# A two-layer attention kernel: tiles transposed in fp32r form, and softmax steps moved between slots

## The chip, the cores and the metric

The kernel runs on one core of one Trainium2 chip. The metric is device time in microseconds (us), the median over runs; lower is better.

## The reference, cut to what matters

The input `x` has 16 images of 256 channels and 32 x 32 = 1024 tokens. Two attention layers follow each other on each image; the output is the second layer's.

```python
# layer 0: four heads of width 64, softmax over the keys
qkv = xt @ Wp.T + bp;  q, k, v = split(qkv.reshape(B, N, 4, 192))
attn = softmax(einsum('bihd,bjhd->bijh', q, k) * 64**-0.5, axis=2)
x = (einsum('bijh,bjhd->bihd', attn, v).reshape(B, N, 256) @ Wo.T + bo + xt)
# layer 1: group norm (8 groups), then one head of width 256
q, k, v = split(einsum('oc,bchw->bohw', qkv_w, group_norm(x)))
attn = softmax(einsum('bnc,bcm->bnm', q, k) * 256**-0.5)
out = x + einsum('oc,bchw->bohw', proj_w, attn @ v) + proj_b
```

## The kernel before

**Precision.** Each float32 operand of a large product is split into an upper part, written by ScalarE (ACT) as fp32r, and a lower part, the difference, written by VectorE (DVE) or GpSimd (POOL). A product is then two or three fp32r products on TensorE (PE). An fp32r product leaves one matmul record in the trace; a plain float32 product leaves two.

**Tiles and units.** Scores are worked on in tiles of 128 queries by 1024 keys. Four tiles make a unit (512 queries). An image has eight units of layer 0 (called `("H", head, half)`) and two of layer 1 (`("L", 0, half)`), so 40 tiles, and the 16 images have 640.

**Slots.** Each engine runs the same list of slots in its own order; nothing but semaphores ties them. There is a prologue, then 15 passes of a body of 40 slots, then a last part. A body begins with the last three layer-0 units of one image, goes on with the first five layer-0 units of the next, and ends with the two layer-1 units. In a slot `s` PE does, in this order: the value products of tile `s - 2`; the transposes of tile position `s` (two columns of 128 keys of all four tiles of the unit, so eight 128 x 128 transposes); a fill (a projection, named in `SCHEDULE`) if the slot has one; the scores of the tile six slots ahead (`LEAD`). The next part's first tiles are the last six scores of a body (`NEXT_TILES`).

**The rest of a slot.** ACT copies the two transposed banks as upper parts (`pt_hi`), takes the exponential of the score of the slot before (`probs`, with the row sum `den`), and then the upper part of the fill and the slot's tasks. DVE takes the maximum of the score of the slot before (`negmax`), the reciprocal of the sum of the score of two slots before (`rden`), the two lower parts `pt_lo`, a finished unit's result from `acc` (`take_result`), then the lower part of the fill and the tasks. POOL multiplies `probs` by `rden` (`norm_done`) and has some lower parts.

**What makes PE wait.** Scores and fills alternate between two PSUM buffers (`ring`): a score waits until the exponential two entries before it is done, a fill's successor until the fill's lower part is done. Transposes alternate between two banks (`tbank`): each waits for the lower part two before it. The first transposes of a unit wait until POOL has multiplied the unit's fourth tile.

**Around the end of a body.** The score of a body's last slot (the tile `("H", 3, 0)`, number 1) has its maximum and exponential in slot 0 of the next body. There the fill `K0` and the next score follow on PE, and that score needs the buffer which this exponential frees. The last slot also has the value products of three tiles and `take_result` of a layer-1 unit.

The identity matrix `ident` and `probs` are float32, and so are the transposes.

Of the kernel before, what the change touches and what calls it, by code (L numbers as in the profile page):

```python
# [27 lines left out]
F32R = mybir.dt.float32r  # L28
ALU = mybir.AluOpType
# [3 lines left out]
P = 128  # L33
# [101 lines left out]

def softmax_tile(kind, s):

    if s == 0:
        return None if kind == PRO else (*NEXT_TILES[-1], 0)
    return SLOTS[kind][s - 1]["score"]  # L140


def norm_tile(kind, s):

    if s == 0:
        return None if kind == PRO else (*NEXT_TILES[-2], 0)
    return softmax_tile(kind, s - 1)


def softmax_order(kind):  # L150
    return [t for t in (softmax_tile(kind, s) for s in range(len(SLOTS[kind]))) if t]


def norm_order(kind):
    return [t for t in (norm_tile(kind, s) for s in range(len(SLOTS[kind]))) if t]

# [91 lines left out]
def build_program(nc, x, Wp, bp, Wo, bo, norm_w, norm_b, qkv_w, proj_w, proj_b, out):  # L248
# [4 lines left out]
    with ctx:  # L253
# [5 lines left out]


        x_stage = sb("x_stage", [P, HW])
        resid = sb("resid", [P, CC, HW])
# [5 lines left out]
        v_st = sb("v_st", [P, HEADS, JT, 2 * D], F32R)  # L268
        probs = sb("probs", [P, 2 * IT, HW])
        pt_hi = sb("pt_hi", [P, 4, HALF], F32R)  # L270
# [18 lines left out]
        ident = sb("ident", [P, P])  # L289
        gmean = sb("gmean", [P, P])  # L290

        negmax = sb("negmax", [P, 2 * IT])
# [168 lines left out]
        def pe_part(pe, kind, n):  # L461
# [10 lines left out]
            def take_ring(key):  # L472

                i = ring_keys.index(key)
                if i >= 2:
                    old, previous = ring_keys[i - 2], False
                elif kind == PRO:
                    return ring[at.ring_buffer(key)]
                else:
                    old, previous = ORDER["ring_full"][BODY][i - 2], True  # L480
                if isinstance(old, str):
                    pe.wait_ge(lo_done, at.of("lo_done", old))
                elif previous and old[:2] == NEXT_TILES[-1]:
                    pe.wait_ge(exp_done, at.of("exp_done", (*old[:2], 0)))
                else:
                    pe.wait_ge(exp_done, at.of("exp_done", old, previous))
                return ring[at.ring_buffer(key)]
# [119 lines left out]
            def transposes(s):  # L607
                u, it, _ = slots[s]["tile"]
                if it == 0:

                    pe.wait_ge(norm_done, at.of_tile("norm_done", (u, IT - 1, 0)))
                for u, jt in jts(slots, s):

                    i = ORDER["t_full"][kind].index((u, jt))
                    if i >= 2 or kind != PRO:
                        pe.wait_ge(tlo_done, at.base("t_full") + i - 1)
                    for q in range(IT):
                        last = nc.tensor.transpose(tbank[jt % 2][:, q * P:(q + 1) * P],  # L618
                                                   probs[:, buf(u, q), jt * P:(jt + 1) * P], ident[:, :])
                    last.then_inc(t_full, 1)  # L620
# [62 lines left out]
        def act_part(act, kind, n):  # L683
# [7 lines left out]
            def exponent(tile):  # L691
                u, it, _ = tile
                act.wait_ge(max_done, at.of("max_done", tile))

                free_probs(act, at, tile)
                b = buf(u, it)
                nc.scalar.activation(probs[:, b, :], ring[ring_of(at, tile)][:, :], ACT.Exp, bias=negmax[:, b:b + 1],  # L697
                                     accum_out=den[:, b:b + 1]).then_inc(exp_done, 1)

            def fill_hi(name):  # L700
                src = ring[at.ring_buffer(name)]
                act.wait_ge(ring_full, at.of("ring_full", name))
                if name in ("w0", "w1"):
                    cc = int(name[1])
# [107 lines left out]
            for s, sl in enumerate(slots):  # L812
# [13 lines left out]
                for u in done if last_slot else []:  # L826
                    take_lower(u)
                tile = softmax_tile(kind, s)
                if tile:
                    exponent(tile)  # L830
                if sl["fill"] and sl["fill"] not in NO_HI:
                    fill_hi(sl["fill"])
                for name in stage_tasks(sl, kind, n):
                    task(name)


        def dve_part(dve, kind, n):
# [88 lines left out]
            def take_result(u):  # L926
# [9 lines left out]
                else:  # L936
# [5 lines left out]
                    last.then_inc(acc_done, 1)  # L942

            for s, sl in enumerate(slots):
                tile = softmax_tile(kind, s)
                if tile:
                    b = buf(*tile[:2])
                    dve.wait_ge(ring_full, ring_value(at, tile))
                    nc.vector.tensor_reduce(negmax[:, b:b + 1], ring[ring_of(at, tile)][:, :], axis=AX.X, op=ALU.max,  # L949
                                            negate=True).then_inc(max_done, 1)  # L950
                tile = norm_tile(kind, s)
                if tile:
                    b = buf(*tile[:2])
                    dve.wait_ge(exp_done, at.of_tile("exp_done", tile))
                    nc.vector.reciprocal(rden[:, b:b + 1], den[:, b:b + 1]).then_inc(rden_done, 1)  # L955
                done = finished(slots, s)
                urgent = s + 1 < len(slots) and any(
                    slots[v]["tile"][0][0] == "L" for v in value_slots(slots, s + 1)) or ("H", 3, 1) in done
                for u in done if urgent else []:
                    take_result(u)  # L960
                if sl["stat"]:
                    take_stat(sl["stat"])
                if sl["tile"]:
                    for u, jt in jts(slots, s):

                        i = ORDER["t_full"][kind].index((u, jt))
                        dve.wait_ge(thi_done, at.base("t_full") + i + 1)
                        lower(pt_lo[:, jt % 4, :], tbank[jt % 2][:, :], pt_hi[:, jt % 4, :]).then_inc(tlo_done, 1)
                for u in [] if urgent else done:
                    take_result(u)  # L970
                if sl["fill"]:
                    fill_lo(sl["fill"])
                for name in stage_tasks(sl, kind, n):
                    task(name)


        def pool_part(pool, kind, n):
# [15 lines left out]
            for s, sl in enumerate(slots):  # L993
                tile = norm_tile(kind, s)
                if tile:
                    b = buf(*tile[:2])
# [24 lines left out]
        def ring_back(at, key):  # L1021
# [4 lines left out]
            return min(found)  # L1026

        def ring_value(at, tile):

            if tile in ORDER["ring_full"][at.kind]:  # L1030
                return at.of("ring_full", tile)
            return at.of("ring_full", (tile[0], tile[1], 1), previous=True)

        def ring_of(at, tile):
            if tile in ORDER["ring_full"][at.kind]:
                return at.ring_buffer(tile)
            first = 0 if at.kind == PRO else len(ORDER["ring_full"][PRO])
            return (first - 1 - at.back("ring_full", (tile[0], tile[1], 1))) % 2

# [71 lines left out]
```

## Time and profile before

| | |
|---|---|
| median of 3 runs | 2987.33 us (2986.51 to 2987.96) |
| the profiled execution's own time | 2984.7 us |
| its span, first to last instruction | 2983.0 us |
| mean granted TensorE clock | 0.992 of full speed |
| PE busy with matmuls | 2817.7 us, 94% of the span |
| DVE, ACT, POOL busy | 2004.4 us (67%), 1806.7 us (61%), 1467.3 us (49%) |

The profile is one execution. A matmul's record covers its way through the array, and the next one starts long before the record ends; what a stream of matmuls costs is read from the distance of their starts (the step), not from the record's length. A row of the timeline gives start and length in us, and in brackets how long the engine had been idle before it and what ended that. Rows of like instructions are merged, with their count.

### The profile page before, as it was taken

The numbers are of one execution on the slowest core, as the hardware profiler recorded it, in microseconds if no ns is written. First come the engines' busy times: TensorE is split into PE (matmuls) and PEld (weight loads), VectorE is DVE, ScalarE is ACT, GpSimd is POOL, SyncE is SP. The second block draws the span as 40 slices with busy tenths as digits, with TensorE's granted clock in tenths as the row PEclk, the third lists the DMA queues.
The fourth block names the chain that finished last, engine by engine and source line by source line (L and its number), as shares of the span: only waits on it lengthen the run. The fifth ranks groups of instructions, "written<-read, shape, count | busy, mean of one in ns | idle before, by whom it ended". The sixth has DMA issues, their size and how long they took to land.

```text
span 2983.0 us, 48869 instructions
## 1 busy us (share of the span) xinstructions
PE 2817.7 (94%) x15460; PEld 2365.7 (79%) x15460; DVE 2004.4 (67%) x3128; ACT 1806.7 (61%) x3146; POOL 1467.3 (49%) x825
## 2 busy tenths in 40 slices
PE   6899999999999999999999999999999999999978
PEld 5778787787887888878888877878778888788867
DVE  3776766767667576675866757676675766757653
ACT  3775665656657475665756657566575665657552
POOL 2654545554455454554545545454554545545432
PEclk9999999999999999999999999999999999999999
DMA  3220212102121011211202112021210212102000
GB/s 96 52 59 15 55 40 69 40 15 54 40 69 40 23 50 37 69 40 34 56 26 62 40 51 58 15 55 40 69 40 16 54 40 69 40 27 57 17 29 15
DMA packets 45931, 131.80 MB, mean 44 GB/s; under 512 B 8752, under 2 KB 10800, under 8 KB 45616
## 3 DMA queue, kind: packets, MB, share of 16 engines
q1 hardware_dynamic: 45616, 127.96, 16.4%
q8 instruction: 154, 2.52, 0.3%
q14 instruction: 161, 1.32, 0.1%
HBM read 35.66 MB, written 16.78 MB: 18 GB/s over the span
## 4 chain that ended last, share of the span: by engine, by line
issue 45%; POOL 37%; PE 13%; DVE 2%; DMA 1%; ACT 1%; POOLq 1%; SPq 1%; DVEq 0%; ACTq 0%
POOL probs L998 34%; PE ring L468 7%; PE tbank L618 2%; PE acc L468 2%; POOL chan_lo L1018 2%; POOL og_lo L1018 1%; PE acc L652 1%; PE acc L650 1%; DVE negmax L949 1%; POOLq L997 1%; DVE pt_lo L844 0%; DMA k_ll<-k_ll 0%; POOL rstd L1007 0%; DMA q_st<-o_f 0%; ACT pt_hi L689 0%
## 5 line engine op out<-in xcount | busy, mean ns | idle before, releaser
L998 POOL TENSOR_TENSOR probs<-probs,rden 128x1024 f32<-128x1024 f32 x640 | 1219.2, 1906 | 1264.0 <-DVE rden L955 1263.1
L689 ACT ACTIVATE pt_hi<-tbank 128x512 fp32r<-128x512 f32 x1280 | 699.0, 596 | 733.0 <-PE tbank L618 729.7
L844 DVE TENSOR_TENSOR pt_lo<-tbank,pt_hi 128x512 fp32r<-128x512 f32 x1280 | 819.6, 682 | 323.9 <-ACT pt_hi L689 318.4
L949 DVE TENSOR_REDUCE negmax<-ring 128x1 f32<-128x1024 f32 x640 | 778.7, 1217 | 143.9 <-PE ring L468 122.2
L697 ACT ACTIVATE probs<-ring,negmax 128x1024 f32<-128x1024 f32 x640 | 717.3, 1121 | 99.5 <-DVE negmax L949 90.6
L618 PE MATMUL tbank<-ident,probs 128*128 128x128 f32 x5120 | 682.5, 275 | 75.0 <-DVE pt_lo L844 43.8
L618 PEld LDWEIGHTS tbank<-ident,probs 128*128 128x128 f32 x5120 | 593.4, 142 | 192.7 <-DVE pt_lo L844 100.8
L468 PE MATMUL ring<-k_hh,q_st 128*128 128x512 f32 x1024 | 435.1, 425 | 37.3 <-ACT probs L697 32.6
L468 PE MATMUL ring<-k_ll,q_st 128*128 128x512 f32 x1024 | 403.6, 394 | 0.0
L652 PE MATMUL acc<-pt_lo,v_st 128*128 128x512 f32 x1024 | 402.5, 393 | 0.0
L650 PE MATMUL acc<-pt_hi,v_st 128*128 128x512 f32 x1024 | 400.5, 391 | 0.0
L468 PEld LDWEIGHTS ring<-k_hh,q_st 128*128 128x128 f32 x1024 | 193.9, 189 | 77.7 <-ACT probs L697 40.6
L650 PEld LDWEIGHTS acc<-pt_hi,v_st 128*128 128x128 f32 x1024 | 192.6, 188 | 42.1
L652 PEld LDWEIGHTS acc<-pt_lo,v_st 128*128 128x128 f32 x1024 | 192.4, 188 | 42.1 <-DVE pt_lo L844 0.2
L468 PEld LDWEIGHTS ring<-k_ll,q_st 128*128 128x128 f32 x1024 | 194.9, 190 | 26.4
L468 PE MATMUL ring<-chan_hi,og_hi 128*128 128x512 f32 x512 | 207.8, 406 | 0.0
L468 PE MATMUL acc<-pt_hi,v_hi 128*128 128x512 f32 x512 | 201.2, 393 | 0.6 <-DVE resid L940 0.6
L468 PE MATMUL ring<-chan_lo,og_hi 128*128 128x512 f32 x512 | 200.0, 391 | 0.0
L468 PE MATMUL ring<-chan_hi,og_lo 128*128 128x512 f32 x512 | 199.5, 390 | 0.0
L468 PE MATMUL acc<-pt_hi,v_lo 128*128 128x512 f32 x512 | 199.3, 389 | 0.0
L468 PE MATMUL acc<-pt_lo,v_hi 128*128 128x512 f32 x512 | 158.7, 391 | 0.0
L1018 POOL TENSOR_TENSOR chan_lo<-x_stage,chan_hi 128x1024 fp32r<-128x1024 f32 x47 | 111.7, 2376 | 93.7 <-ACT chan_hi L689 93.7
(104 smaller groups left out, 3493.6 us busy)
## 6 DMA issues: line engine op xcount, KB each, us to landing
k_hh<-k_hh SPq DMA_DIRECT2D x96, 256.0 KB, 2.9
k_ll<-k_ll SPq DMA_DIRECT2D x96, 256.0 KB, 4.3
resid<-in_x_dram SPq DMA_DIRECT2D x32, 512.0 KB, 4.2
out_dram<-resid SPq DMA_DIRECT2D x64, 256.0 KB, 2.1
x_stage<-in_x_dram SPq DMA_DIRECT2D x31, 512.0 KB, 3.3
q_st<-q_st SPq DMA_DIRECT2D x32, 256.0 KB, 3.6
q_st<-o_f SPq DMA_DIRECT2D x32, 256.0 KB, 3.8
q_st<-x_stage SPq DMA_DIRECT2D x32, 256.0 KB, 3.3
```

Of the source, the lines that this page charges most:

```text
L468: last = nc.tensor.matmul(dst, lhs, rhs, start=start and i == 0, stop=stop and i == len(terms) - 1)
L618: last = nc.tensor.transpose(tbank[jt % 2][:, q * P:(q + 1) * P], probs[:, buf(u, q), jt * P:(jt + 1) * P], ident[:, :])
L650: nc.tensor.matmul(acc[u[2]][:, :], v, hi, start=first, stop=False)
L652: last = nc.tensor.matmul(acc[u[2]][:, :], v, lo, start=False, stop=final)
L689: return nc.scalar.activation(dst, src, ACT.Identity, **kw)
L697: nc.scalar.activation(probs[:, b, :], ring[ring_of(at, tile)][:, :], ACT.Exp, bias=negmax[:, b:b + 1], accum_out=den[:, b:b + 1]).then_in ...
L844: return nc.vector.tensor_tensor(dst, src, hi.bitcast(F32), ALU.subtract)
L949: nc.vector.tensor_reduce(negmax[:, b:b + 1], ring[ring_of(at, tile)][:, :], axis=AX.X, op=ALU.max, negate=True).then_inc(max_done, 1)
L997: pool.wait_ge(rden_done, at.of("rden_done", tile))
L998: pool.tensor_tensor(probs[:, b, :], probs[:, b, :], rden[:, b:b + 1].to_broadcast([P, HW]), ALU.mult).then_inc(norm_done, 1)
L1018: pool.tensor_tensor(lo[:, cc, cols], src, hi[:, cc, cols].bitcast(F32), ALU.subtract).then_inc(split_lo, 1)
```

## The change

It has three parts.

1. `probs` gets a second name `probs_word` at the same address with type fp32r, the identity a copy `ident_word` of that type (one ACT instruction in the prologue, in the fill `w0`), and the eight transposes of a slot read these and write `tbank` as fp32r. The transposes of the weights in the prologue stay float32.
2. The score of a part's last slot gets its maximum (DVE, after the lower parts and ahead of `take_result`) and its exponential (ACT, at the end) in that same slot. The helpers `ring_value` and `ring_of` for a score left over from the part before go.
3. The reciprocal of a unit's fourth tile goes from the slot after its exponential to the end of the exponential's own slot on DVE (behind the fill and the tasks), and POOL's multiplication of it into that slot, ahead of POOL's tasks there. Reciprocals of the two tiles left over from the part before are both in slot 0.

```diff
-def softmax_tile(kind, s):
+def softmax_tiles(kind, s):
     if s == 0:
-        return None if kind == PRO else (*NEXT_TILES[-1], 0)
-    return SLOTS[kind][s - 1]["score"]
+        return []
+    last = [SLOTS[kind][s]["score"]] if s == len(SLOTS[kind]) - 1 else []
+    return [t for t in [SLOTS[kind][s - 1]["score"]] + last if t]

-def norm_tile(kind, s):
+def norm_tiles(kind, s, late):
+    if late:
+        return [t for t in softmax_tiles(kind, s) if t[1] == IT - 1]
     if s == 0:
-        return None if kind == PRO else (*NEXT_TILES[-2], 0)
-    return softmax_tile(kind, s - 1)
+        return [] if kind == PRO else [(*t, 0) for t in NEXT_TILES[-2:]]
+    return [t for t in softmax_tiles(kind, s - 1) if t[1] != IT - 1]
...
+        probs_at = (nc.sbuf_base + 31) // 32 * 32
+        probs = sb("probs", [P, 2 * IT, HW])
+        probs_word = nc.alloc_sbuf_tensor_at("probs_word", [P, 2 * IT, HW], F32R, offset=probs_at)
...
+        ident_word = sb("ident_word", [P, P], F32R)
...
                     for q in range(IT):
-                        last = nc.tensor.transpose(tbank[jt % 2][:, q * P:(q + 1) * P],
-                                                   probs[:, buf(u, q), jt * P:(jt + 1) * P], ident[:, :])
+                        last = nc.tensor.transpose(tbank[jt % 2][:, q * P:(q + 1) * P].bitcast(F32R),
+                                                   probs_word[:, buf(u, q), jt * P:(jt + 1) * P], ident_word[:, :])
...
+                if name == "w0":
+                    upper(ident_word[:, :], ident[:, :])
...
-                tile = softmax_tile(kind, s)
-                if tile:
+                for tile in softmax_tiles(kind, s)[:1]:
                     exponent(tile)
                 if sl["fill"] and sl["fill"] not in NO_HI:
                     fill_hi(sl["fill"])
                 for name in stage_tasks(sl, kind, n):
                     task(name)
+                for tile in softmax_tiles(kind, s)[1:]:
+                    exponent(tile)
...
             for s, sl in enumerate(slots):
...
+                for tile in softmax_tiles(kind, s)[:1]:
+                    maximum(tile)
+                for tile in norm_tiles(kind, s, False):
+                    reciprocal(tile)
...
+                for tile in softmax_tiles(kind, s)[1:]:
+                    maximum(tile)
                 for u in [] if urgent else done:
                     take_result(u)
                 if sl["fill"]:
                     fill_lo(sl["fill"])
                 for name in stage_tasks(sl, kind, n):
                     task(name)
+                for tile in norm_tiles(kind, s, True):
+                    reciprocal(tile)
...
-                tile = norm_tile(kind, s)
-                if tile:
+                for tile in norm_tiles(kind, s, False) + norm_tiles(kind, s, True):
```

## Rows read from the trace of the kernel before

**Rows 1.** The page: span, and part 1, busy time of each engine.

```profile
span 2983.0 us, 48869 instructions
PE 2817.7 (94%) x15460; PEld 2365.7 (79%) x15460; DVE 2004.4 (67%) x3128; ACT 1806.7 (61%) x3146; POOL 1467.3 (49%) x825
```

**Rows 2.** Waits of PE: total us, times, longest.

```profile
PE ring L468 <- ACT probs L697: 33.2, 19, 2.6
PE tbank L618 <- POOL probs L998: 31.0, 38, 1.8
```

**Rows 3.** Groups by form: busy us, mean ns of one, idle before.

```profile
L618 PE MATMUL tbank<-ident,probs 128*128 128x128 f32 x5120 | 682.5, 275 | 75.0 <-DVE pt_lo L844 43.8 <-POOL probs L998 31.0
L468 PE MATMUL ring<-probs 128*128 128x256 f32 x16 | 5.4, 513 | 2.0 <-DVE mhalf L863 2.0
```

**Rows 4.** Timeline of PE: starts in three streams of matmuls.

```profile
1002.03 1.04 PE L618 MATMUL tbank<-ident,probs 128*128 128x128 f32 x8
...
1003.37 0.39 PE L468 MATMUL ring<-chan_hi,og_lo 128*128 128x512 f32 x1
...
1005.41 0.39 PE L468 MATMUL ring<-chan_hi,og_lo 128*128 128x512 f32 x1
...
1077.03 0.28 PE L468 MATMUL ring<-wp_hi,chan_hi 128*128 128x256 f32 x1
...
1079.42 0.28 PE L468 MATMUL ring<-wp_hi,chan_lo 128*128 128x256 f32 x1
```

**Rows 5.** Timeline of weight loads (PEld): a pair of transposes, a pair of products.

```profile
28.02 0.14 PEld L548 LDWEIGHTS ring<-ident,probs 128*128 128x128 f32 x1 [0.27 <-DVE k_ll L847]
28.08 0.14 PEld L548 LDWEIGHTS ring<-ident,probs 128*128 128x128 f32 x1
...
1002.79 0.19 PEld L468 LDWEIGHTS ring<-chan_hi,og_hi 128*128 128x128 f32 x1
1002.90 0.19 PEld L468 LDWEIGHTS ring<-chan_lo,og_hi 128*128 128x128 f32 x1
```

**Rows 6.** Timeline of slots 0 to 2: the first body, then the sixth.

```profile
130.62 0.33 PE L618 MATMUL tbank<-ident,probs 128*128 128x128 f32 x1 [1.82 <-POOL probs L998]
...
141.85 0.27 PE L618 MATMUL tbank<-ident,probs 128*128 128x128 f32 x1
...
1038.27 1.03 PE L618 MATMUL tbank<-ident,probs 128*128 128x128 f32 x8
...
1041.45 1.23 DVE L949 TENSOR_REDUCE negmax<-ring 128x1 f32<-128x1024 f32 x1 [1.57 <-issue]
...
1044.32 0.50 PE L468 MATMUL ring<-k_hh,q_st 128*128 128x512 f32 x1 [2.28 <-ACT probs L697]
...
1052.54 1.03 PE L618 MATMUL tbank<-ident,probs 128*128 128x128 f32 x8
```

**Rows 7.** Timeline of the sixth body, slots 10 to 15: DVE and PE.

```profile
1081.99 1.22 DVE L949 TENSOR_REDUCE negmax<-ring 128x1 f32<-128x1024 f32 x1
...
1084.38 1.22 DVE L949 TENSOR_REDUCE negmax<-ring 128x1 f32<-128x1024 f32 x1
...
1087.77 1.09 PE L618 MATMUL tbank<-ident,probs 128*128 128x128 f32 x8 [0.74 <-POOL probs L998]
...
1091.61 0.75 DVE L934 SCALAR_TENSOR_TENSOR o_f<-acc,bias,o_f 64x512 f32<-64x512 f32 x1
...
1095.98 1.22 DVE L949 TENSOR_REDUCE negmax<-ring 128x1 f32<-128x1024 f32 x1
...
1096.08 1.04 PE L618 MATMUL tbank<-ident,probs 128*128 128x128 f32 x8
```

**Rows 8.** Windows (length, busy PE, PEld, DVE, ACT, POOL): layer-1 slot; slots 10-14.

```profile
1159.30:1163.80 4.50, 4.50 (x25) 3.84 (x24) 2.56 (x5) 2.18 (x4) 1.90 (x1) 1.00 0.00 0
1081.40:1096.10 14.70, 13.96 (x82) 11.53 (x81) 13.60 (x25) 12.06 (x23) 10.83 (x7) 1.00 0.01 2
```

**Rows 9.** Timeline of PE, sixth body: the transposes of slot 22.

```profile
1130.61 1.25 PE L618 MATMUL tbank<-ident,probs 128*128 128x128 f32 x8 [1.75 <-DVE pt_lo L844]
```

More of the change, by code:

```diff
@@ L133, in ring_order @@
     return out
-def softmax_tile(kind, s):
+def softmax_tiles(kind, s):
     if s == 0:
-        return None if kind == PRO else (*NEXT_TILES[-1], 0)
-    return SLOTS[kind][s - 1]["score"]
-def norm_tile(kind, s):
+        return []
[4 more added lines that the diff above has]
+        return [t for t in softmax_tiles(kind, s) if t[1] == IT - 1]
     if s == 0:
-        return None if kind == PRO else (*NEXT_TILES[-2], 0)
-    return softmax_tile(kind, s - 1)
+        return [] if kind == PRO else [(*t, 0) for t in NEXT_TILES[-2:]]
+    return [t for t in softmax_tiles(kind, s - 1) if t[1] != IT - 1]
 def softmax_order(kind):
-    return [t for t in (softmax_tile(kind, s) for s in range(len(SLOTS[kind]))) if t]
+    return [t for s in range(len(SLOTS[kind])) for t in softmax_tiles(kind, s)]
 def norm_order(kind):
-    return [t for t in (norm_tile(kind, s) for s in range(len(SLOTS[kind]))) if t]
+    return [t for s in range(len(SLOTS[kind])) for late in (False, True) for t in norm_tiles(kind, s, late)]
 def per_slot(kind, of):
@@ L268, in build_program @@
         v_st = sb("v_st", [P, HEADS, JT, 2 * D], F32R)
-        probs = sb("probs", [P, 2 * IT, HW])
         pt_hi = sb("pt_hi", [P, 4, HALF], F32R)
@@ L482, in take_ring @@
                     pe.wait_ge(lo_done, at.of("lo_done", old))
-                elif previous and old[:2] == NEXT_TILES[-1]:
-                    pe.wait_ge(exp_done, at.of("exp_done", (*old[:2], 0)))
                 else:
@@ L696, in exponent @@
                 b = buf(u, it)
-                nc.scalar.activation(probs[:, b, :], ring[ring_of(at, tile)][:, :], ACT.Exp, bias=negmax[:, b:b + 1],
+                nc.scalar.activation(probs[:, b, :], ring[at.ring_buffer(tile)][:, :], ACT.Exp, bias=negmax[:, b:b + 1],
                                      accum_out=den[:, b:b + 1]).then_inc(exp_done, 1)
@@ L942, in take_result, with maximum, reciprocal @@
                     last.then_inc(acc_done, 1)
-            for s, sl in enumerate(slots):
-                tile = softmax_tile(kind, s)
-                if tile:
[L947 to L950, printed above, removed]
-                tile = norm_tile(kind, s)
[L952 to L955, printed above, removed]
+            def maximum(tile):
+                b = buf(*tile[:2])
+                dve.wait_ge(ring_full, at.of("ring_full", tile))
+                nc.vector.tensor_reduce(negmax[:, b:b + 1], ring[at.ring_buffer(tile)][:, :], axis=AX.X, op=ALU.max,
+                                        negate=True).then_inc(max_done, 1)
+            def reciprocal(tile):
+                b = buf(*tile[:2])
+                dve.wait_ge(exp_done, at.of_tile("exp_done", tile))
+                nc.vector.reciprocal(rden[:, b:b + 1], den[:, b:b + 1]).then_inc(rden_done, 1)
+            for s, sl in enumerate(slots):
+                for tile in softmax_tiles(kind, s)[:1]:
+                    maximum(tile)
+                for tile in norm_tiles(kind, s, False):
+                    reciprocal(tile)
                 done = finished(slots, s)
@@ L993, in pool_part @@
             for s, sl in enumerate(slots):
-                tile = norm_tile(kind, s)
-                if tile:
+                for tile in norm_tiles(kind, s, False) + norm_tiles(kind, s, True):
                     b = buf(*tile[:2])
@@ L1026, in ring_back @@
             return min(found)
[L1028 to L1038, printed above, removed]
         def free_probs(act, at, tile):
```

## The prediction

> **What bounds the kernel now.** I read the page first: PE has matmuls in flight for 94% of the span, the next engine, DVE, is busy for 67% [rows 1]. So PE's own work sets most of the time. A share over the whole run hides two things, so I went on to the waits, to the steps of the matmul streams, and to windows of single slots.
>
> The steps [rows 4]: eight transposes take 1.04 us with one record's length of 0.27 in it, so (1.04 - 0.27)/7 = 0.109 us each, and the mean record of 275 ns [rows 3] is latency that overlaps. Products of fp32r with 512 columns start (1005.41 - 1003.37)/9 = 0.227 us apart, those with 256 columns (1079.42 - 1077.03)/20 = 0.120. From these two: 0.42 ns a column and some 12 ns that don't shrink. The float32 transposes, 128 columns in 109 ns, pay about twice that per column.
>
> With these steps PE needs 4 x 0.227 + 8 x 0.109 + 4 x 0.227 = 2.69 us in a plain layer-0 slot and 4.51 in a slot with a layer-1 unit's scores (12 products) or value products (12, against 4). In the windows [rows 8] the layer-1 slot is full for PE (4.50 of 4.50) with DVE at 2.56. In slots 10 to 14 PE has 13.96 of 14.70 and DVE 13.60: there the two engines are nearly level. DVE's cycle in such a slot is 1084.38 - 1081.99 = 2.39 us [rows 7].
>
> PE's waits that the change addresses are few: 31.0 us until POOL has multiplied the fourth tile, 33.2 us until an exponential frees a score buffer [rows 2].
>
> **Part 1, the transposes.** 16 images x 40 slots x 8 = 5120 of them [rows 3]. No fp32r transpose is in the trace. Lower bound of its step: the line through the fp32r products, 120 - 128 x 0.42 = 66 ns. Upper bound: the 120 ns of the 256-column products, in case loading the weights and not streaming sets that step. For the loads [rows 5]: two loads for transposes start 28.08 - 28.02 = 0.06 us apart, two for products 0.11. If the transposing load keeps its 60 ns and the 12 ns that don't shrink come on top, the step is 72; the starts are given to 10 ns, so I take 75. That saves 34 ns each, 8 x 34 = 0.27 us a slot, where PE alone sets the slot.
>
> Against it stands a rule. Rows show product loads 110 ns apart and transposing loads 60 [rows 5]. The Trainium skill, page "TensorE: Matmul & The Clock Gate", section "LDWEIGHTS (loading the stationary operand)", gives a load as its columns over 1.2 GHz whatever the data, 107 ns for 128. By that rule, an estimate from the page, no form of transpose steps below 107 ns and part 1 brings nothing; the trace agrees for products and not for float32 transposes, and no run here has yet shown the fp32r ones.
>
> Where the saving counts, by slot of the body:
> - Slots 27 to 39 (13 slots): PE-bound, DVE has 4.50 - 2.56 = 1.94 us of slack. 13 x 0.27 x 15 bodies = 53 us.
> - Slots 8, 9, 16 to 19, 23 to 26 (10 slots): fills or neighbours of fills, 5 us or so of PE work; the fill's lower part holds DVE into the next slot, so a part is lost. I take three quarters: 10 x 0.27 x 0.75 x 15 = 30 us (bounds 0 and 41).
> - Slots 20 to 22: PE waits 1.75 us for a lower part [rows 9], which hangs on the group norm's chain through ACT, DVE and POOL. Faster transposes wait longer. Nothing.
> - Slots 2 to 7 and 10 to 15: under part 3.
>
> **Part 2, the last slot's score.** At a body's start the maximum comes 1041.45 - 1038.27 = 3.2 us after the transposes, behind `take_result` and 1.57 us of issue, and the score of slot 0 stands still for 2.28 us [rows 6]. In the last slot DVE is free while PE does that score's successors, a tile's 12 value products (2.7 us); the maximum takes 1.22, so `take_result`, queued behind it, is not late, and the exponential follows in time. All of the 33.2 us [rows 2] should go. What is late next is the fill `K0`'s lower part, which gates the second fill; the first body, where the trace has no such ring wait, still takes 141.85 - 130.62 = 11.23 us for slots 0 and 1, against 1052.54 - 1038.27 = 14.27 in the sixth [rows 6]. That difference is more than 33.2/15 = 2.2 us a body, so the term holds: 33 us, and I give slots 0 and 1 no saving from the transposes.
>
> **Part 3, the fourth tile's reciprocal.** In slot 12 the transposes start after 0.74 us of waiting for POOL [rows 7]; the reciprocal is taken in slot 11 behind that slot's maximum. Taken at the end of slot 10 it is some 1.3 us earlier, and the wait goes. What is late next is DVE. From its maximum at 1081.99 five slots of 2.39 us, one `take_result` of 0.75, and two late reciprocals that wait up to 0.1 us each for the exponential give 1081.99 + 11.95 + 0.75 + 0.2 = 1094.9 for the maximum now at 1095.98 [rows 7]. Faster transposes make PE's need 8 x 0.227 + 8 x 0.075 = 2.42 us a slot, under DVE's 2.39 + 0.75/4, so DVE sets this stretch. The transposes of slot 15 now end at 1096.08 + 8 x 0.109 = 1096.95; their second half must wait for the lower part that ends at 1094.9, and would end at 1094.9 + 4 x 0.075 = 1095.2. Gain 1.7 us. Slots 2 to 7 have the same pattern: 2 x 1.7 x 15 = 51 us (bounds: the waits alone, 31.0 [rows 2], and 2 x (0.74 + 6 x 0.27) x 15 = 71 if DVE didn't bind).
>
> What the added wait costs: queued behind the late reciprocal are the next slot's maximum and lower parts, and for these wait ACT's exponential and PE's transposes. In the 23 slots of part 1 DVE's slack hides it; in the two stretches it is in the sum. Without that cover, at an exponential that ends 0.5 us after the lower parts, it would be 4 x 0.5 x 15 = 30 us. POOL's multiplication moves ahead of POOL's tasks in every fourth slot, 1.9 us [rows 8]; the only task with a load behind it there, `y0` in slot 34, is needed three slots (13 us) later. No DMA moves. The identity's copy is one instruction, under DVE's 1.22 us for eight times its elements, once.
>
> **The sum.** Prologue and last part: 40 slots, 40 x 0.27 = 11 us at most; with DVE binding in part of them and some waits removed, 10. Together 53 + 30 + 33 + 51 + 10 = 177 us. The profiled execution took 2984.7 us (span 2983.0 [rows 1] and 1.7 around it); 2984.7 - 177 = 2808. The median of the runs is 2.6 us above the profiled one, so 2810.
>
> **Rivals.**
> 1. The transposes don't get faster: the fp32r load costs what product loads cost. For it: every fp32r load in the trace is one of those, 110 ns apart [rows 5]. Against: the transposing loads differ from them already. At 109 ns, parts 2 and 3 alone: 33 + 31 = 64, so 2984.7 - 64 + 2.6 = 2923. At 120 ns, 11 ns x 8 x 37 slots (all but 20 to 22) x 16 = 52 comes back: 2975, still 0.4% faster.
> 2. Slower: a transpose is taken apart into two passes, as a plain float32 product is (16 records for the 8 products of the prologue [rows 3]). At 2 x 109 = 218 ns it adds 109 x 8 x 37 x 16 = 516 us: 2923 + 516 = 3440. It decides from 64 us / (8 x 37 x 16) = 13.5 ns above today's step, 122 ns, just above my upper bound. Against it: the float32 transposes leave one record each, and fp32r products too.
> 3. The streams reach their lower bound, 66 ns: 43 ns saved, 0.34 us a slot. 66 + 39 + 33 + 52 + 12 = 202: 2785. This is my forecast with a better price.
> 4. DVE binds more than I count: no gain from the ten slots and only the waits in the two stretches, 177 - 30 - 20 = 127: 2860.
>
> **Chances.** Forecast with rivals 3 and 4 (step 60 to 95 ns): 0.68, own range 2765 to 2865. Unchanged step, 2923: 0.18. Step near 120, 2975: 0.09, of which 0.02 ends within 0.2% (2981 to 2993, about what a measurement of this kernel tells from no change). Two passes: 0.05. So faster 0.93, same 0.02, slower 0.05. The range takes the first two: 2760 to 2935, which leaves 0.14 out.
>
> **What would show it.** Right: eight transposes in about 0.27 + 7 x 0.075 = 0.80 us; layer-1 slots 4.24 us apart; no wait of PE's ring on ACT's exponential at a body's start, and a wait on `K0`'s lower part in its place; PE's waits on POOL near nothing, those on `pt_lo` longer; DVE nearly without idle time in slots 2 to 7 and 10 to 15. Wrong: a record stream still 0.109 us apart; layer-1 slots still 4.52; or maxima further apart than 2.39 us in the plain slots because the late reciprocal waits for the exponential.

## The result, and the profile after

The changed kernel takes 2900.5 us (median of 4 runs) against 2987.6: ratio 0.9709, 95% interval 0.9692 to 0.9726. It gains 87 us where 177 were forecast.

The page after the change, span and busy time of each engine:

```profile
span 2897.5 us, 48870 instructions
PE 2753.6 (95%) x15460; PEld 2275.5 (79%) x15460; DVE 2017.0 (70%) x3128; ACT 1814.6 (63%) x3147; POOL 1463.5 (51%) x825
```

Against [rows 1], PE's busy time falls by 64 us only. The waits of PE (total us, times, longest):

```profile
PE tbank L622 <- DVE pt_lo L851: 49.0, 45, 2.8
PE ring L474 <- DVE k_ll L854: 16.1, 15, 1.2
PE tbank L622 <- POOL probs L1012: 12.0, 35, 1.9
...
PE ring L474 <- ACT probs L701: 5.4, 6, 1.5
PE ring L474 <- DMA q_st<-o_f: 4.2, 2, 3.3
```

Both waits of [rows 2] shrank, 33.2 to 5.4 and 31.0 to 12.0 us, and a wait on `K0`'s lower part stands at every body's start. So the moved steps did what they were moved for. To see where the rest went, I took the start of each slot's transposes in both traces and averaged each slot's length over the 15 bodies (us):

| slots | before | after | x 15 | forecast |
|---|---|---|---|---|
| 0, 1 | 13.18 | 11.50 | -25 | -33 |
| 2 to 6 | 14.87 | 14.09 | -12 | -51 with 10 to 14 |
| 7 to 9 | 13.97 | 13.99 | 0 | -30 with 15 to 19 and 23 to 26 |
| 10 to 14 | 14.68 | 13.96 | -11 | above |
| 15 to 19 | 25.74 | 24.93 | -12 | above |
| 20 to 22 | 14.54 | 15.70 | +17 | 0 |
| 23 to 26 | 18.32 | 18.07 | -4 | above |
| 27 to 39 | 66.30 | 64.30 | -30 | -53 |

Prologue and last part give 9 of 10. (The forecast counted slots 7 and 15 with the two stretches; here they stand with their neighbours.) Three places miss by most: the PE-bound slots, the two stretches of slots 2 to 6 and 10 to 14, and slots 20 to 22, which got slower. Slots 0 and 1 miss by less.

**PE-bound slots.** Timeline of PE after the change, two layer-1 slots of the seventh body:

```profile
1304.20 0.79 PE L622 MATMUL tbank<-ident_word,probs_word 128*128 128x128 f32 x8
1304.82 0.47 PE L474 MATMUL ring<-chan_hi,og_hi 128*128 128x512 f32 x1
1305.13 0.39 PE L474 MATMUL ring<-chan_lo,og_hi 128*128 128x512 f32 x1
...
1308.56 0.79 PE L622 MATMUL tbank<-ident_word,probs_word 128*128 128x128 f32 x8
```

and of its weight loads (PEld), the second and the eighth of these eight transposes and the first product behind them:

```profile
1304.20 0.14 PEld L622 LDWEIGHTS tbank<-ident_word,probs_word 128*128 128x128 f32 x1
...
1304.70 0.14 PEld L622 LDWEIGHTS tbank<-ident_word,probs_word 128*128 128x128 f32 x1
1304.79 0.19 PEld L474 LDWEIGHTS ring<-chan_hi,og_hi 128*128 128x128 f32 x1
```

The six steps from the second load to the eighth take 0.50 us, 83 ns each, not 75. The transposes themselves start 60 ns apart in the first two steps and 83 in the other five, so the eight starts span 0.54 us (1304.20 to 1304.74, from the same trace), against 0.76 before: 0.22 us less. Part of that is lost again behind them. The hand-over to the products got longer: the product behind the first one starts at 1305.13, 0.39 us after the last transpose, against 0.34 before (1002.79 to 1003.13). The products that follow start up to 4 ns further apart, some 15 ns in all. The layer-1 slot is 4.36 us long (1308.56 - 1304.20), against 4.525 before on the mean: 0.16 us saved, not 0.27.

**Slots 20 to 22.** Timeline of PE in slot 22, with three of the fill's twelve products:

```profile
1274.46 1.14 PE L622 MATMUL tbank<-ident_word,probs_word 128*128 128x128 f32 x8 [1.82 <-DVE pt_lo L851]
...
1275.82 0.39 PE L474 MATMUL ring<-chan_lo,a_hi 128*128 128x512 f32 x1
...
1278.06 0.63 PE L474 MATMUL ring<-chan_lo,a_hi 128*128 128x512 f32 x1
1278.49 0.63 PE L474 MATMUL ring<-chan_hi,a_lo 128*128 128x512 f32 x1
```

and windows there (length, busy PE, PEld, DVE, ACT, POOL, granted clock, DMA share, GB/s):

```profile
1270.00:1274.46 4.46, 2.57 (x14) 1.76 (x12) 3.29 (x6) 3.45 (x7) 4.46 (x3) 1.00 0.59 124
1274.46:1276.20 1.74, 1.67 (x11) 1.43 (x12) 1.74 (x3) 1.74 (x4) 1.74 (x2) 0.99 1.04 224
1276.20:1279.60 3.40, 3.40 (x10) 2.62 (x9) 1.84 (x4) 1.25 (x3) 2.92 (x2) 0.50 0.62 199
1279.70:1281.70 2.00, 2.00 (x10) 1.64 (x9) 0.53 (x1) 1.02 (x1) 0.00 (x0) 1.00 0.00 0
```

After PE stood still for 1.82 us the granted clock is 0.50 (1.2 GHz) in the third window, with PE full: the 512-column products step 0.43 us (1278.49 - 1278.06), not 0.227. That costs about 1.6 us, and slot 22 lasts 7.29 us in place of 5.69. The granted clock falls so in slot 22 of 11 of the 15 bodies; in the trace of before it does in none, though the wait there was 1.75 us [rows 9]. (Counted by length, slot 22 is over 6.5 us in 12 bodies after and in one before. In the twelfth, and in that one, the clock is 1.00, and PE stands still a second time, 0.79 and 0.67 us, for the landing of `K1`'s copies.)

**Slots 0 and 1.** Windows of the kernel before, with the same columns: slot 1 of the sixth body, slot 1 of the eighth, slot 22 of the sixth:

```profile
1045.38:1052.54 7.16, 7.16 (x30) 5.78 (x29) 3.90 (x6) 3.52 (x5) 1.90 (x1) 0.76 0.67 141
1410.54:1416.52 5.98, 5.72 (x29) 4.62 (x28) 3.93 (x6) 3.41 (x5) 1.90 (x1) 1.00 0.60 127
1130.61:1136.46 5.85, 5.85 (x28) 4.65 (x29) 4.14 (x7) 4.13 (x7) 4.66 (x3) 1.00 0.65 177
```

The kernel before has low clocks here: in five bodies the granted clock falls in slot 0 or 1 (0.76 over slot 1 of the sixth), after the change in one. In bodies at full clock slots 0 and 1 together go from some 13.1 to 11.3 us, 1.8 us a body. The wait on the exponential gives 28 us in the whole run, and the wait on `K0`'s lower part, which was 3.2 us before, takes 13 of them back.

**The two stretches.** Timeline of DVE, POOL and PE in slots 10 to 15, seventh body:

```profile
1227.40 1.21 DVE L954 TENSOR_REDUCE negmax<-ring 128x1 f32<-128x1024 f32 x1
...
1228.76 3.75 POOL L1012 TENSOR_TENSOR probs<-probs,rden 128x1024 f32<-128x1024 f32 x2 [0.52 <-DVE rden L960]
...
1229.88 0.16 DVE L960 RECIPROCAL rden<-den 128x1 f32<-128x1 f32 x1
...
1232.64 0.87 PE L622 MATMUL tbank<-ident_word,probs_word 128*128 128x128 f32 x8 [0.28 <-POOL probs L1012]
...
1233.83 1.29 DVE L851 TENSOR_TENSOR pt_lo<-tbank,pt_hi 128x512 fp32r<-128x512 f32 x2 [0.23 <-ACT pt_hi L693]
...
1240.98 1.23 DVE L954 TENSOR_REDUCE negmax<-ring 128x1 f32<-128x1024 f32 x1
```

The fourth tile's reciprocal comes early, at 1229.88, but POOL is still at the third tile's multiplication: the two run back to back until 1232.51, PE waits 0.28 us for it, and DVE then waits 0.23 us for ACT. From the maximum of slot 10 to that of slot 15 DVE needs 13.58 us (before 13.99 [rows 7]; 12.9 forecast).

### The profile page after: what moved, and what is told of

Its sections match the earlier page's. It is cut to its first block, busy times and chain, and to the rows that moved or that the text cites. A ratio compares the mean times of both kernels' runs of the same rounds, so it can differ in the third digit from the quotient of the medians.

```text
span 2897.5 us, 48870 instructions
## 1 busy us (share of the span) xinstructions
PE 2753.6 (95%) x15460; PEld 2275.5 (79%) x15460; DVE 2017.0 (70%) x3128; ACT 1814.6 (63%) x3147; POOL 1463.5 (51%) x825
## 4 chain that ended last, share of the span: by engine, by line
issue 45%; POOL 37%; PE 12%; DVE 2%; DMA 2%; ACT 1%; SPq 1%; POOLq 1%; DVEq 0%; ACTq 0%
POOL probs L1012 32%; PE ring L474 7%; POOL chan_lo L1032 3%; PE acc L474 2%; POOL og_lo L1032 2%; PE tbank L622 2%; PE acc L656 1%; PE acc L654 1%; DMA q_st<-o_f 1%; DVE pt_lo L851 1%; DMA k_ll<-k_ll 1%; POOLq L1011 0%; DVE negmax L954 0%; POOL rstd L1021 0%; SPq L389 0%
## 5 line engine op out<-in xcount | busy, mean ns | idle before, releaser
L622 PEld LDWEIGHTS tbank<-ident_word,probs_word 128*128 128x128 f32 x5120 | 505.0, 140 | 192.6 <-DVE pt_lo L851 111.2
L622 PE MATMUL tbank<-ident_word,probs_word 128*128 128x128 f32 x5120 | 542.7, 245 | 65.7 <-DVE pt_lo L851 49.0
L815 ACT ACTIVATE o_f<-acc 64x512 f32<-64x512 f32 x128 | 76.2, 595 | 106.4 <-PE acc L656 102.9
```

Of the source, the lines that this page charges most:

```text
L815: nc.scalar.activation(o_f[D * (h % 2):D * (h % 2) + D, h // 2, c * HALF:(c + 1) * HALF], acc[c][D:2 * D, :], ACT.Identity).then_inc(acc_l ...
```

## The experiments

Ratios are to the kernel before, run on the same chip, with 95% intervals; 0.001 is 3 us. Unless said otherwise a kernel is the changed one with one edit.

### The parts by themselves

`e1_form_alone` is the kernel before with the fp32r lines of the diff ahead of the prediction and no others, `e2_moves_alone` the changed kernel without them:

```diff
-nc.tensor.transpose(tbank[...].bitcast(F32R), probs_word[...], ident_word[:, :])
+nc.tensor.transpose(tbank[...], probs[...], ident[:, :])
```

`e3_no_late_reciprocal`:

```diff
 def norm_tiles(kind, s, late):
     if late:
-        return [t for t in softmax_tiles(kind, s) if t[1] == IT - 1]
+        return []
...
-    return [t for t in softmax_tiles(kind, s - 1) if t[1] != IT - 1]
+    return [t for t in softmax_tiles(kind, s - 1)]
```

> Kernel before with part 1 alone: the transposes in fp32r form, softmax steps where they were. Theory: an fp32r transpose steps 83 ns instead of 109, and the first product after eight of them starts 45 ns later, so a slot that PE sets gains 8 x 26 - 45 = 0.16 us; slots 27 to 39 give 30 us, the fills' slots 16, prologue and last part 9; slots 20 to 22 cost 17, because shorter transposes leave PE with less to do there and the granted clock falls to 0.5 in slot 22; the slots that wait for POOL give under 5. About 2987 - 41 = 2946 us (2935 to 2957), mean slot 22 near 6.9 us. Rival: the low clock comes from the moved softmax steps. Then no loss here: about 2929, slot 22 at 5.7.

> The changed kernel with float32 transposes: parts 2 and 3 alone. Theory: body boundary 25 us and the waits for POOL in slots 4, 6, 12, 14 some 20 us less, nothing elsewhere, slot 22 as before the change (5.8 us): about 2943 us (2933 to 2953). Rival (the low clock in slots 20 to 22 comes from the moved steps): 17 us of loss here, 2960, slot 22 near 6.9. By the prediction on record 33 + 31 = 64: 2923.

> The changed kernel with part 3 undone: every reciprocal in the slot after its exponential. Theory: POOL's two multiplications in slots 2 and 10 come back to back, so part 3 brings 1.3 us of an earlier reciprocal but little of it reaches PE; worth 10 to 25 us: 2910 to 2925, with PE's waits for POOL back at 45 us or more. By the prediction on record part 3 was worth 51: 2951.

Measured: e1 2953.4 us (0.9876, 0.9859 to 0.9892), e2 2947.5 (0.9855, 0.9839 to 0.9871), e3 2919.9 (0.9763, 0.9747 to 0.9780). So part 1 alone is worth 1.24% or 37 us; part 2 on top of it (0.9876 to 0.9763) 34, which the prediction had as 33; part 3 on top of both (0.9763 to 0.9709) 16. In e3 PE waits 31.8 us for POOL, not the 45 or more that were expected. Not all of the 34 us of part 2 are the wait's: in e1 the granted clock falls in slot 1 of nine bodies, in e3 of one, and by the lengths of these slots that is an estimated 10 us. In e1 slots 27 to 39 give 30 us and slots 20 to 22 lose 17, as expected; the clock falls in slot 22 of 11 bodies. But in e2 it does too, in 7 bodies, and 11 us are lost there. Neither part alone owns the low clock: my theory that the shorter transposes bring it was too narrow, and so was its rival. The change also gave `probs` another address; e2 keeps that, and its slots 27 to 39 take 66.31 us, as before.

### Is it PE's standing still that lowers the clock?

`e6_f32_in_three_slots` gives slots 20 to 22 the old transposes, `e7_scores_twice` gives PE more products there:

```diff
+                        if kind == BODY and s in (20, 21, 22):           # e6
+                            last = nc.tensor.transpose(tbank[...], probs[...], ident[:, :])
...
-                    for j in range(2):
+                    for j in list(range(2)) * times:                    # e7
...
-                    scores(sl["score"])
+                    scores(sl["score"], 2 if kind == BODY and s in (20, 21) else 1)
```

> The changed kernel with float32 transposes in slots 20 to 22 of the body alone. Theory (the short transposes leave PE too little work there, and the granted clock falls): the slower transposes make the kernel faster, slot 22 back near 5.8 us, 15 x 1.1 = 17 us less: about 2884 us (2880 to 2890). Rival (the fall does not come from the transposes): 15 x 3 x 0.16 = 7 us more at most, 2900 to 2907, slot 22 still near 6.9.

> The changed kernel with the four score products of slots 20 and 21 issued twice, with the same result: 0.9 us of work in each of two slots in which PE stands still for 0.9 and 1.8 us. Theory (the granted clock falls because PE stands still there): no fall, slot 22 at 5.7 us in nearly all bodies, 12 x 1.6 = 19 us less: about 2881 us (2876 to 2888) though there is more work. Rival (what falls is not set by that idle time): slot 22 still near 6.9 us, 2899 to 2920.

Measured: e6 2897.3 (0.9697, 0.9680 to 0.9713), the clock low in slot 22 of 6 bodies and the slot 6.46 us on the mean; e7 2886.5 (0.9656, 0.9640 to 0.9672), low in none, 5.78 on the mean. PE's timeline in e7, slot 22:

```profile
1268.88 1.14 PE L622 MATMUL tbank<-ident_word,probs_word 128*128 128x128 f32 x8 [0.91 <-DVE pt_lo L851]
...
1270.93 0.39 PE L474 MATMUL ring<-chan_lo,a_hi 128*128 128x512 f32 x1
1271.15 0.39 PE L474 MATMUL ring<-chan_hi,a_lo 128*128 128x512 f32 x1
```

The wait is 0.91 us, half of 1.82, the same products step 0.22 to 0.23 us, and a kernel with 120 more products is faster: 0.9656 against 0.9709, 16 us. So with these waits half filled the fall is gone; the later kernels with the same filling, e14 and e16, have none in slot 22 either. The wait's length does not decide alone: e6's time can't be told from the changed kernel's, and behind the same wait of 1.75 us, and with float32 transposes in these slots, the clock falls in no body before the change, in 6 in e6 and in 7 in e2, whose slots 15 to 21 are as long as before. Why stays open.

### Shortening the wait itself

`e8_m0_first` starts the group norm's chain sooner, `e10_both_halves_early` moves its second half as well:

```diff
+                first = ["m0"] if kind == BODY and "m0" in sl["do"] else []
+                for name in first:
+                    task(name)
                 if sl["fill"]:
                     fill_lo(sl["fill"])
...
-        19: ["m0", "h0"], 20: ["m1", "h1"]
+        19: ["m0", "m1", "h0", "h1"]                     # e10: and m1 in first
```

> The changed kernel with DVE's multiplication m0 in slot 19 ahead of K1's lower part instead of behind it. In the trace m0's inputs are there 2.5 us before it runs, and DVE stands still for 2.39 us ahead of that lower part. Theory: the group norm's chain, which sets slots 20 to 22, starts 2 us sooner; PE's waits on pt_lo (49 us) fall by 1.7 us a body, 25 us, and with the wait gone the clock does not fall, 17 us: about 2858 us (2848 to 2872). Rival (something else in these slots is as late, POOL's 2.37 us steps or the copies of q): 2885 to 2900.

> The changed kernel with both halves of the group norm's output in slot 19: m0 and m1 ahead of K1's lower part, h0 and h1 behind K1's upper part, where m1 and h1 came in slot 20 and held slot 21's upper parts on ACT. Theory (with m0 alone moved, the wait of slot 20 went and came back in slot 22 behind m1 and h1): slot 20 3.9 us, slot 21 2.7, slot 22 5.7, together 12.3 us against 15.7, 15 x 3.4 = 51 us less, 2849 us (2840 to 2860), and the clock does not fall in slot 22. Rivals: the clock falls all the same, 2865 to 2875; or POOL's two steps of 2.4 us in a row hold a multiplication that PE needs, 2880 or more.

Measured: e8 2909.0 (0.9729, 0.9712 to 0.9747), e10 2944.0 (0.9856, 0.9835 to 0.9878). Both miss, e10 by 95 us; e8 can't be told from the changed kernel, e10 is slower. Timeline of e8, slots 21 and 22 (DVE's `m1`, ACT's `h1`, PE):

```profile
1274.52 2.22 DVE L930 TENSOR_SCALAR x_stage<-resid,ga,gb 128x1024 f32<-128x1024 f32 x1
1276.77 1.06 ACT L693 ACTIVATE chan_hi<-x_stage 128x1024 fp32r<-128x1024 f32 x1 [2.19 <-DVE x_stage L930]
...
1279.85 0.37 PE L622 MATMUL tbank<-ident_word,probs_word 128*128 128x128 f32 x2 [2.74 <-DVE pt_lo L851]
```

Slot 20 falls from 3.89 to 2.82 us, as wanted, but now `m1` runs beside POOL's multiplication and takes 2.22 us, ACT holds slot 21's upper parts behind `h1`, and PE's two waits become one of 2.74; the clock falls in slot 22 of 13 bodies. In e10 the second half meets a wait that I had not looked for (timeline of DVE, then of PE):

```profile
1281.02 1.82 DVE L930 TENSOR_SCALAR x_stage<-resid,ga,gb 128x1024 f32<-128x1024 f32 x1 [2.59 <-DMA q_st<-x_stage]
1282.76 1.27 DVE L854 SCALAR_TENSOR_TENSOR k_ll<-ring,bias,k_hh 128x1024 fp32r<-128x1024 f32 x1
...
1284.08 0.80 PE L474 MATMUL ring<-k_hh,q_st 128*128 128x512 f32 x1 [3.87 <-DVE k_ll L854]
```

`m1` writes the buffer from which `Q1`'s copies are read, and until they have landed it holds `K1`'s lower part and PE behind it. Behind that wait of 3.87 us the clock is low too: 0.50 from 1284.08 to 1290.05.

### The transposes' hand-over

`e11_last_one_f32` puts the last of a slot's eight transposes back to float32:

```diff
+                        if (u, jt) == jts(slots, s)[-1] and q == IT - 1:
+                            last = nc.tensor.transpose(tbank[...], probs[...], ident[:, :])
```

> The changed kernel with the last of a slot's eight transposes in float32 form. Theory (the first product after the transposes starts 45 ns later than before the change because its 110 ns weight load no longer lies under a transpose of 109): a 109 ns stream at the end covers the load, 83 + 45 = 128 ns become 109: a layer-1 slot goes from 4.36 to 4.34 us and the kernel gains some 5 us, 2890 to 2900. Rival (the 45 ns is something else, for instance a change of form between transpose and product): the slot goes to 4.39 us or more, 2900 to 2910.

Measured: 2894.6 (0.9689, 0.9670 to 0.9708). The intervals overlap, so the total decides nothing; the mean layer-1 slot goes from 4.36 to 4.35 us, slots 27 to 39 from 64.30 to 64.16. That sign speaks for the uncovered load and is half the size of the 0.02 us expected.

### What holds slots 2 to 6 and 10 to 14

`e5_third_late_too` takes the third tile's reciprocal late as well, `e12_norm_in_halves` splits POOL's multiplication of fourth tiles, and `e9_both` and `e13_chain_and_halves` join them to the m0 edits:

```diff
-        return [t for t in softmax_tiles(kind, s) if t[1] == IT - 1]
+        return [t for t in softmax_tiles(kind, s) if t[1] >= IT - 2]      # e5 (and < IT - 2 below)
...
+                    halves = [slice(0, HALF), slice(HALF, HW)] if tile[1] == IT - 1 else [slice(0, HW)]   # e12
+                    for cols in halves:
+                        done = norm_half if cols == slice(0, HALF) else norm_done
```

> The changed kernel with the reciprocal of the third tile at the end of its exponential's slot as well, so that POOL's multiplications of the third and the fourth tile no longer come back to back. Theory (the doubled multiplication is what is left of the wait in slots 4 and 12): the third tile's multiplication starts about 0.5 us sooner, the fourth's with it, and 0.25 + 0.28 us a body go: about 8 us less, 2892 us (2886 to 2897), PE's waits for POOL at 12 us down to 4 or less. Rival (DVE sets these stretches by now, and one more reciprocal waits for an exponential): 2900 to 2908.

> The changed kernel with m0 ahead of K1's lower part and the third tile's reciprocal late too. If both theories hold, the gains add: 2858 - 8 = 2850 us (2840 to 2868). If only the first holds, 2858; if only the second, 2892.

> The changed kernel with POOL's multiplication of each fourth tile in two instructions of 512 columns, the first of which releases the transposes of slots 0, 4, 8, ... (they read the first 256 columns only). Theory (POOL's doubled multiplication is what is left of the wait in slots 4 and 12): the transposes start up to 0.9 us sooner, PE's 12 us of waits for POOL fall below 3, slots 2 to 6 and 10 to 14 take 0.3 to 0.5 us less each: 2882 to 2893 us. Rival (DVE and ACT set these stretches by now): the wait goes and comes back in the next slots, 2896 to 2902.

> The changed kernel with the group norm's two halves in slot 19 and POOL's multiplication of the fourth tiles in halves. If both theories hold, the gains add: about 2839 us (2828 to 2852).

Measured: e5 2911.6 (0.9746, 0.9729 to 0.9762), e9 2913.5 (0.9744, 0.9728 to 0.9761), e12 2896.4 (0.9691, 0.9668 to 0.9714), e13 2936.8 (0.9822, 0.9796 to 0.9848). e9 ends where e5 does, e13 7 us below e10 with overlapping intervals. e5 is slower: POOL's `og_lo` of slot 9 now comes between the two multiplications, and the wait in slot 12 is 0.39 us where it was 0.28. More is lost in slot 15, which grows from 5.27 to 5.68 us: there PE's fill waits for POOL's `og_lo` (6.9 us in 16 waits, 3.6 in one after the change). e12's time can't be told from the changed kernel's, but POOL is out of the way; waits of PE, and its timeline in slot 6:

```profile
PE ring L476 <- DMA q_st<-o_f: 13.4, 9, 3.3
...
PE tbank L626 <- POOL probs L1019: 1.3, 2, 1.1
```

```profile
1211.28 0.79 PE L626 MATMUL tbank<-ident_word,probs_word 128*128 128x128 f32 x8
1213.75 0.50 PE L476 MATMUL ring<-k_hh,q_st 128*128 128x512 f32 x1 [1.68 <-DMA q_st<-o_f]
```

Slots 10 to 14 gain 0.34 us, and DVE now goes from the maximum of slot 10 to that of slot 15 in 13.19 us without a wait in its timeline. But slots 2 to 6 are 0.13 longer: they run into the landing of `Q0`'s copies, which the score of slot 6 needs.

### Filled waits, and the copies sooner

`e14_fill_halves_f32` joins e11, e12 and e7's edit, `e15_fill_m0_first` adds e8's. `e16_all_and_copies` is e14 with SP's waits in another order, so that `Q0`'s first two copies go ahead of the wait for `K0`'s first four, and `e17_copies_alone` has that order alone (the two helpers are written out here, to show the order):

```diff
+                    scores(sl["score"], {0: 2, 20: 2, 21: 2}.get(s, 1) if kind == BODY else 1)    # e14, e16
+                    scores(sl["score"], {0: 2, 21: 3}.get(s, 1) if kind == BODY else 1)           # e15
...
-                sp.wait_ge(k_dup[0], k_done - 2 * 16)
-                for k in (k_hh, k_ll):
-                    copy(k[high, 0, :].bitcast(F32), k[low, 0, :].bitcast(F32), k_dup[0])
                 sp.wait_ge(lo_done, at.of("lo_done", "Q0"))
                 copy(q_st[low, 1, :].bitcast(F32), q_st[high, 0, :].bitcast(F32), q_moved[0])
                 copy(q_st[high, 1, :].bitcast(F32), lower[high, :], q_moved[0])
+                sp.wait_ge(k_dup[0], k_done - 2 * 16)
+                for k in (k_hh, k_ll):
+                    copy(k[high, 0, :].bitcast(F32), k[low, 0, :].bitcast(F32), k_dup[0])
                 sp.wait_ge(q_moved[0], q_done - 16)
```

> The changed kernel with the score products of slots 0, 20 and 21 issued twice, POOL's multiplication of fourth tiles in halves and the last of a slot's transposes in float32. Theory: with PE's standing still filled no body has a low clock in slot 1 or 22 (17 to 20 us), the float32 stream covers a load (5 us), the halves bring 3 us, since slots 2 to 6 stop at the landing of Q0's copies: about 2874 us (2866 to 2882). Rival (the falls move to other waits once these are filled): 2884 to 2895.

> The same with m0 ahead of K1's lower part, the scores of slot 20 issued once and those of slot 21 three times. Theory: slot 20 2.8 us, slot 21 5.6, slot 22 5.8 once its 2.7 us of standing still are two thirds filled, together 14.2 us against 14.5 in the kernel beside it, so 5 us less than that kernel. Rival (the clock falls in the 0.9 us that stay open, or the longer wait outweighs): slot 22 near 7.2, 15 us more than that kernel.

> The kernel with filled waits, halves and float32 last transposes, in which slot 6 grew to 4.13 us, with SP's order of copies changed: Q0's first two copies are issued before SP waits for K0's first four to land, where they stood behind that wait for 2.2 us with their data ready. Theory (slots 2 to 6 stop at the landing of Q0's copies): PE's 20 us of waits for those copies fall below 5, slot 6 goes back to 2.7 us, 15 us and more are gained: about 2855 us (2850 to 2861). Rival (DVE sets these slots, and the DMA wait hides its): slot 6 at 3.5 or more, 2866 to 2874.

> The changed kernel with the new order of copies alone. Theory: in the changed kernel the copies land just in time (4 us of waits in all), so nothing is gained here: 2894 to 2902 us. Rival (the landing already sets slot 6 in the changed kernel): 2880 to 2890.

Measured: e14 2871.7 (0.9600, 0.9584 to 0.9616), e15 2879.0 (0.9624, 0.9607 to 0.9640), e16 2856.9 (0.9559, 0.9543 to 0.9575), e17 2899.1 (0.9699, 0.9682 to 0.9715). In e14 no slot 22 has a low clock (mean 5.69 us), but slot 6 grows to 4.13, in three bodies with a low clock there. In e15 slot 21 is 5.62 as expected and slot 22 6.60, so it ends 7 us above e14, not 5 below. The clock is not the cause: it falls in slot 22 of none of e15's bodies. PE stands still there a second time, for the landing of `K1`'s copies (waits of PE in e15):

```profile
PE ring L476 <- DMA k_ll<-k_ll: 10.1, 14, 1.4
```

Timeline of e14, `Q0`'s lower part on DVE and SP's queue:

```profile
1008.87 1.28 DVE L862 SCALAR_TENSOR_TENSOR o_f<-ring,bias,q_st 128x1024 f32<-128x1024 f32 x1 [2.13 <-ACT q_st L701]
...
1011.18 0.46 SPq L391 DMA_DIRECT2D k_hh<-k_hh  x1
...
1012.39 0.54 SPq L391 DMA_DIRECT2D q_st<-q_st  x1
```

The part is ready at 1010.15, and its copies are issued at 1012.39, behind the wait for `K0`'s. In e16 they come first (timeline of SP's queue, then of PE in slot 6):

```profile
1004.25 0.46 SPq L391 DMA_DIRECT2D q_st<-q_st  x1
...
1005.50 0.50 SPq L391 DMA_DIRECT2D k_hh<-k_hh  x1
...
1013.98 0.73 PE L646 MATMUL tbank<-ident_word,probs_word 128*128 128x128 f32 x7
...
1016.70 1.05 PE L646 MATMUL tbank<-ident_word,probs_word 128*128 128x128 f32 x7
```

Slot 6 is back at 2.72 us, slots 2 to 6 take 13.47 (14.88 in e14), and PE's waits for these copies are 0.4 us in all. The same order alone (e17) gains nothing: those copies bind only once POOL's wait is gone. So behind each limit of this stretch stood the next, within some tenths of a microsecond a body. e16 beats both kernels, by 134 us and by 44.

## Why the prediction was right or wrong

- **The number.** 2900.5 us lies in the stated range of 2760 to 2935, and that is luck: the range joins the forecast's own 2765 to 2865 to rival 1's 2923, and nothing on record gave 2900. The gain is half the forecast because four terms were too large and one had the wrong sign.
- **What bounds.** Right: PE does, and what it saves in the PE-bound slots comes out nearly in full.
- **The step of a transpose.** Right in kind, mis-sized: 83 ns, not 75. The 75 came from one pair of float32 loads in the prologue, 60 ns apart; the fp32r loads start 82 ns apart at the least. And a term was missing. The sum took eight steps as shorter. In the trace seven are, by 0.22 us together, and the eighth, the hand-over to the products, is 45 ns longer; the products behind lose 15 more. That leaves 0.16 us a slot, not 0.27: 30 us instead of 53 in slots 27 to 39. That the 45 ns is the first product's load, which no longer lies under a 109 ns transpose, is only favoured by e11. The sign "eight transposes in about 0.80 us" was met (0.79) and told nothing of the slot. The rule that the prediction set against itself (the Trainium skill, "TensorE: Matmul & The Clock Gate", section "LDWEIGHTS (loading the stationary operand)", 107 ns for a load of 128 columns) doesn't hold for these loads: the trace has them 83 ns apart.
- **The ten slots at three quarters.** 16 us, not 30. Most of the gap is the smaller saving a slot (10 x 0.163 x 0.75 x 15 = 18); and slots 7 to 9 gave nothing at all. The three quarters were a guess.
- **Slots 20 to 22: "Faster transposes wait longer. Nothing."** Wrong in sign, +17 us. This is the step that failed outright: the idle time was in the trace, and I priced it by its length alone. What stands behind it runs at half the clock in 11 bodies. e7 shows that filling half of the wait removes the fall, with 1.1 us a body.
- **Part 2.** Right in kind, over-sized: 25 us in slots 0 and 1, not 33. `K0`'s lower part is late next, as forecast, but the forecast gave that wait no price, and it takes 13 us back (3.2 to 16.1). The check that "the term holds" failed unseen: it compared the first body with the sixth, whose slot 1 ran at a clock of 0.76 and took 7.16 us. With the eighth body's 5.98 and its slot 0 of 7.11 the difference to the first is 1.86 us, below the 2.2 it should exceed. That e1 to e3 give 34, close to the forecast, is luck: an estimated 10 of it are low clocks that e1 has and e3 has not.
- **Part 3 and the two stretches.** 23 us, not 51 (by e3 part 3 gives 16; the rest is part 1's). The prediction moved the reciprocal and forgot who else uses POOL: the third tile's multiplication is at work when the fourth's reciprocal is ready. "What is late next is DVE" was half true. Behind POOL's wait the next limit in slots 10 to 14 is DVE (e12); in slots 2 to 6 it is the copies of `Q0`, which the prediction never named (e12, e16).
- **The added wait** was as cheap as forecast: of the two late reciprocals in slots 10 to 14, one waits 0.07 us and one not at all.
- **The rivals.** Steps of 109 or 120 ns, or two passes, didn't occur. Rival 4 (DVE binds, ten slots give nothing, 2860) lay nearest among those with faster transposes, still 40 us too low, and its reason is seen in part only: the ten slots gave 16.

The shortfall, by the table: 23 (slots 27 to 39) + 14 (ten slots) + 28 (two stretches) + 17 (slots 20 to 22) + 8 (slots 0, 1) + 1 = 91 of the 177 us; the spans differ by 85.5.

## What to carry to other kernels

When an engine's work is made shorter, list what will stand still longer and look at its clock there: a wait costs what comes after it, too. A step that is moved forward gains no more than the engine that takes its result is free; look at that engine's queue at the new time. When two bodies are compared to size a wait, look at the granted clock of both first. And price a new stream from its hand-over to the next one as well as from its own step.

## What the runs showed of the hardware

- In a stream fp32r transposes of 128x128 start 83 ns apart (the first two steps of eight 60), float32 ones 109; two loads for products behind them start 110 apart.
- PE's granted clock was 0.50 while PE was full, in the stretch behind a wait of 1.82 us, in 11 of 15 bodies; with products in half of that wait it stayed at 1.00 (1269.80 to 1273.20 in e7), and slot 22 stayed under 5.9 us in all 15 bodies.
- In e8 the same DVE multiplication (`m1`, x_stage) took 2.20 to 2.22 us in the bodies, where POOL was multiplying beside it, and 0.81 us in the last part, where POOL was not. The Trainium skill, "GPSIMD Engine Reference", section "1. Specifications", says that POOL shares its access to SBUF with DVE, for some kinds of DVE instruction. The durations fit that; which kind this one is, no run here shows.
